# A language-model layer on eight cores: products of w_in moved ahead of the embeddings, codes of group 0 ahead of scales and statistics

## The chip, the cores and the metric

The kernel runs on the 8 cores of one Trainium2 chip, every core with its own 256 tokens and with the whole of the weights. The cores do not speak to each other. The metric is the device time in microseconds (us) of the slowest core. Three executions took 186.88, 188.20 and 188.17 us, a median of 188.17 us.

## The reference, cut to what matters

```python
h = E[x] @ P.T                                     # embedding, 512 columns
n = layernorm(h)
q, k, v, a, g = split(n @ w_in.T, 5)               # 16 heads of 32
q = q * rsqrt(mean(q*q, per head) + eps)
k = tanh(k);  a = clip(sigmoid(a + 2), 0.6, 0.9995);  u = k * v
mem = in chunks of 64: prefix = cumprod(a); prefix * (state + cumsum(u / max(prefix, 1e-6)))
h = h + (sigmoid(g) * (q * mem) + (1 - sigmoid(g)) * v) @ w_out.T
n = layernorm(h)
gate, up, down = 4-bit codes * scales per 32 inputs     # each 512 x 4096
h = h + (gelu(n @ gate.T) * (n @ up.T)) @ down.T
```

## The kernel before, in words

A core holds two token tiles of 128 (t = 0, 1). Five engines each have their own list of instructions, written out by hand, and run it in order; semaphores tie the lists together. So an instruction that waits holds up everything behind it on its engine, and this case is about the order of these lists in the first 60 us.

**Weights folded with P.** Since h = E[x] P^T, the product n @ w_in^T is taken as embedding times (w_in P)^T. `fold(i)` (line 479) makes on TensorE one of ten pieces of w_in P, four matmul pairs each (line 485), as soon as piece i of w_in has landed and a bank is free, which it is once `copy_wc(i-2)` on ScalarE (line 317) has copied the piece before the last one out of it. The pieces are, in order, q for two halves of the heads ("units" 0 and 1), then a, k, v of unit 0, a, k, v of unit 1, g of both.

**Embeddings.** GpSimd issues two indirect gathers (line 259), one for each tile; `turn_emb(t)` (line 463) transposes what came, ScalarE copies it (`copy_emb`, line 305), `make_h(t)` (line 467) multiplies by P and leaves h in a bank. VectorE takes the statistics of h (`first_stats`, line 750), ScalarE the root (`first_std`), VectorE scales the embedding (`scale_emb`, line 756), TensorE transposes it again (`turn_embs`, line 477) and ScalarE copies it (`copy_embs`). Then `make_piece(i)` (line 493) gives the projections.

**Attention on VectorE.** `prefix`, `key_value`, `weigh_key_value`, `scan_memory`, `norm_q`, `query_memory`, `less_value`, `gate_memory`, `add_value` (lines 759 to 828) run for unit 0 on both tiles, and for unit 1 on each tile by itself. The three `add_value` raise `y_ready` to 1, 2 and 3; `project` (line 525) waits for them. `norm_q(u)` waits for `turn_rates(u)` of TensorE (line 518).

**Scales and codes.** The scales (768 KB, line 234) go by VectorE (`pmax`, line 903), a maximum over partitions on GpSimd (line 270), VectorE (`scale_factors`, line 719), ScalarE (line 404), VectorE (`scales_high`, `scales_low`) and a store to HBM, from which each of eight groups of FFN weights reads its own. Codes (`packed`, 384 KB a group) are unpacked on VectorE (`unpack_shift`, line 680, three instructions; `unpack_join`, line 690, two), converted on ScalarE (`convert(g, m)`, line 295), and multiplied by the scales on VectorE (lines 705 and 710).

**FFN.** 16 steps over 8 groups: gate and up products (line 546), then down products (line 571) two steps behind.

**SyncE's queue.** One queue carries all loads, in the order of lines 227 to 243. Two waits stand in it: for `rows_ready` (the row numbers of the gather, from VectorE) and for `pool_zero` (GpSimd has issued both gathers).

Of the kernel before, what the change touches and what calls it, by code (L numbers as in the profile page):

```python
# [34 lines left out]
GROUPS = 8  # L35
# [17 lines left out]
N_PIECES = len(PIECES)  # L53
# [39 lines left out]
def lm_layer(nc, ids, table, p_rows, w_in, w_out, all_scales, packed, scale_parts, out):  # L93
    with ExitStack() as ctx:
# [110 lines left out]
        def flat(ap):  # L205
            return ap.rearrange("p a b -> p (a b)")
# [11 lines left out]
        def _(sp):  # L218
            def load_w_in(j):
                sp.dma_start(flat(w_in_sb[:, j]), w_in[j]).then_inc(w_in_in[j], 16)  # L220
# [8 lines left out]
            load_w_in(0)  # L229

            sp.wait_ge(rows_ready, 1)
            load_w_in(1)
            sp.wait_ge(pool_zero, 1)
            sp.dma_start(flat(scales_sb), all_scales).then_inc(scales_in, 16)
            load_w_in(2)
            load_packed(0)
            load_w_in(3)
            load_packed(1)
            for j in range(4, N_PIECES):
                load_w_in(j)  # L240
# [42 lines left out]
        def _(act):  # L283
# [106 lines left out]
            copy_wc(0)  # L390
            copy_emb(0)
            copy_emb(1)
            first_std(0)
            first_std(1)
            copy_wc(1)
            copy_embs(0)
            copy_embs(1)
            square(0)
            copy_wc(2)
# [6 lines left out]
            copy_wc(3)  # L406
# [8 lines left out]
            rates(0)  # L415
# [3 lines left out]
            convert(0, 0)  # L419
            copy_wc(6)  # L420
            decay(1)
            rates(1)
            copy_wc(7)
            key(1)
            value(1)
# [5 lines left out]
            convert(0, 1)  # L431
            nc.scalar.activation(warm[:, 2:3], bias[:, 0:1], ACT.Sqrt)
            second_std(0)
            second_norm(0)
            x2_high(0)
            convert(0, 2)
            convert(1, 0)
# [6 lines left out]
            for s in range(STEPS):  # L444
                g = s // 2 + 1
                ffn_gelu(s)
                if s % 2 == 0 and g < GROUPS:
                    convert(g, 1)
                ffn_high(s)
                if s % 2 == 0 and g < GROUPS:  # L450
                    convert(g, 2)
                if s % 2 == 1 and g + 1 < GROUPS:
                    convert(g + 1, 0)

        @block.tensor
        def _(pe):
# [138 lines left out]
            fold(0)  # L595
            turn_emb(0)
            pe.wait_ge(pt_copied, 1)
            turn_emb(1)
            make_h(0)
            make_h(1)  # L600
            fold(1)
            turn_embs(0)
            turn_embs(1)
            fold(2)
# [3 lines left out]
            fold(3)  # L608
            pe.wait_ge(mask_ready, 1)
            sum_squares(0)  # L610
            make_piece(2)
            sum_squares(1)
            fold(4)
# [6 lines left out]
            turn_rates(0)  # L620
            pe.wait_ge(a_sig, 1)
            make_piece(5)
            fold(7)
            pe.wait_ge(k_tanh, 1)
            make_piece(6)
            pe.wait_ge(v_copied, 1)
            make_piece(7)
            turn_rates(1)
            fold(8)
            fold(9)  # L630
# [37 lines left out]
        def _(dve):  # L668
# [228 lines left out]

            first_stats(0)
            first_stats(1)
            scale_emb(0)  # L900
# [3 lines left out]
            unpack_shift(0)  # L904
            scale_factors()
            unpack_join(0)
# [8 lines left out]
            norm_q(0)  # L915
            key_value(0, whole)
            weigh_key_value(0, whole)
            prefix(1)
            scan_memory(0, whole)
            query_memory(0, whole)  # L920
            less_value(0, whole)
            key_value(1, first_tile)
            weigh_key_value(1, first_tile)
            norm_q(1)
            scan_memory(1, first_tile)
            query_memory(1, first_tile)
            gate_memory(0, whole, 1)
            less_value(1, first_tile)
            add_value(0, whole)
            gate_memory(1, first_tile, 2)  # L930
            add_value(1, first_tile)
            key_value(1, second_tile)
            weigh_key_value(1, second_tile)
            scan_memory(1, second_tile)
            query_memory(1, second_tile)
            second_stats(0)
            second_variance(0)
            less_value(1, second_tile)
            norm_factors(0)
            gate_memory(1, second_tile, 3)  # L940
# [14 lines left out]
            for s in range(STEPS):  # L955
                g = s // 2 + 1
# [76 lines left out]
```

## Time and profile before

| | |
|---|---|
| profiled execution | 188.62 us |
| its span, slowest core (core 2) | 186.8 us |
| spans of the 8 cores | 181.1 to 186.8 us |
| PE busy | 175.6 us, 94% |
| DVE busy | 133.9 us, 72% |
| ACT busy | 89.6 us, 48% |
| chain that ended last | PE 86%, DVE 5%, DMA 5% |

PE is TensorE's matmul, PEld its load of weights, DVE VectorE, ACT ScalarE, POOL GpSimd, SP SyncE. All times count from a core's own first instruction. The profiled execution took 1.8 us more than the longest span. Matmuls overlap in a timeline, so the next group of matmuls starts a little before the one ahead of it is shown to end; starts are what to compare.

### The profile page before, as it was taken

Reading aid. Unit: us, or ns where it says so; the run is one execution under the profiler, and the core shown is the slowest. Engines: PE = TensorE matmul, PEld = TensorE weight load, DVE = VectorE, ACT = ScalarE, POOL = GpSimd, SP = SyncE. Lnnn points to the kernel's source line nnn. Section 1 sums busy time; section 2 is a strip of 40 time slices with the busy share of each in tenths; the row PEclk is TensorE's granted clock in tenths of the full one; section 3 lists DMA queues with packets and bytes.
Section 4 is the critical chain, followed back from the end, with each engine's and each line's share of the span. In section 5 each row is a group of like instructions: output and inputs, shape, how many; then the busy total and the mean of one; then the engine's idle time right before and its main releaser. Section 6 shows DMA issues by size and latency. Waiting matters only on the chain.

```text
span 186.8 us, 3221 instructions; the slowest of 8 cores (181.1 to 186.8 us)
## 1 busy us (share of the span) xinstructions
PE 175.6 (94%) x1352; PEld 139.5 (75%) x1352; DVE 133.9 (72%) x203; ACT 89.6 (48%) x110; POOL 10.0 (5%) x19
## 2 busy tenths in 40 slices
PE   6849999999978999999999999999999999999990
PEld 2435898887448997878878788787877878778760
DVE  4303999798798899999999779597597961711321
ACT  3111377946476983756727715744552572121100
POOL 4300102020000100101001001000100000000000
PEclk9996999999999999999999999999999999999999
DMA  5969999879000150703704400600600000000003
GB/s 55 250 160 311 341 339 332 330 206 208 0 5 0 26 146 12 228 16 84 171 1 147 111 0 11 161 0 0 168 4 0 4 0 0 0 4 0 0 0 116
DMA packets 4974, 18.43 MB, mean 99 GB/s; under 512 B 704, under 2 KB 960, under 8 KB 4832
## 3 DMA queue, kind: packets, MB, share of 16 engines
q1 hardware_dynamic: 3600, 11.01, 19.1%
q0 software_dynamic: 1360, 7.21, 16.5%
q8 instruction: 11, 0.18, 0.4%
q14 instruction: 3, 0.02, 0.1%
HBM read 16.91 MB, written 1.31 MB: 98 GB/s over the span
## 4 chain that ended last, share of the span: by engine, by line
PE 86%; DVE 5%; DMA 5%; issue 1%; POOL 1%; ACT 0%; DVEq 0%
PE ps L546 44%; PE ps L571 22%; PE ps L485 8%; DMA early<-table,rows 5%; PE ps L493 4%; PE ps L525 2%; PE ps L467 2%; DVE w L705 1%; DVE w L710 1%; PE ps L473 1%; PE ps L509 1%; DVE stats L841 1%; POOL early L259 1%; PE ps L500 0%; PE ps L518 0%
## 5 line engine op out<-in xcount | busy, mean ns | idle before, releaser
L546 PE MATMUL ps<-x2T,w 128*128 128x256 f16 (+1 forms) x480 | 43.5, 251 | 0.6 <-DVE w L710 0.6
L546 PE MATMUL ps<-x2T,early 128*128 128x256 f16 x384 | 43.2, 273 | 0.0
L546 PEld LDWEIGHTS ps<-x2T,w 128*128 128x128 f16 x480 | 39.0, 98 | 4.6 <-DVE w L710 0.8
L546 PEld LDWEIGHTS ps<-x2T,early 128*128 128x128 f16 x384 | 37.6, 98 | 4.3
L863 DVE SCALAR_TENSOR_TENSOR region<-region,undo,ps 128x512 f32<-128x512 f32 x16 | 11.9, 744 | 24.3 <-PE ps L546 24.3
L384 ACT ACTIVATE region<-region 128x512 f16<-128x512 f32 x16 | 10.1, 631 | 33.8 <-DVE region L863 33.8
L295 ACT ACTIVATE early<-codes 128x2048 f16<-128x2048 fp8e4 x12 | 22.7, 1895 | 0.0
L295 ACT ACTIVATE w<-codes 128x2048 f16<-128x2048 fp8e4 x12 | 22.7, 1902 | 0.0
L571 PE MATMUL ps<-w,region 128*128 128x256 f16 (+1 forms) x144 | 22.1, 308 | 0.0
L571 PE MATMUL ps<-early,region 128*128 128x256 f16 (+1 forms) x144 | 21.8, 308 | 0.0
L377 ACT ACTIVATE region<-ps,undo 128x512 f32<-128x512 f32 x16 | 10.9, 682 | 22.1 <-PE ps L546 22.1
L485 PE MATMUL ps<-early 128*128 128x256 f32 x80 | 19.7, 395 | 0.0
L571 PEld LDWEIGHTS ps<-w,region 128*128 128x128 f16 x144 | 14.1, 98 | 6.7
L571 PEld LDWEIGHTS ps<-early,region 128*128 128x128 f16 x144 | 14.1, 98 | 6.7
L485 PEld LDWEIGHTS ps<-early 128*128 128x128 f32 x80 | 15.6, 200 | 3.7 <-DVE early L895 0.8
L705 DVE TENSOR_TENSOR w<-w,scl 128x2048 f16<-128x2048 f16 x12 | 14.6, 1218 | 0.1
L710 DVE TENSOR_TENSOR early<-early,scl 128x2048 f16<-128x2048 f16 x12 | 14.6, 1216 | 0.0
L705 DVE TENSOR_TENSOR early<-early,scl 128x2048 f16<-128x2048 f16 x12 | 14.6, 1216 | 0.0
L710 DVE TENSOR_TENSOR w<-w,scl 128x2048 f16<-128x2048 f16 x12 | 14.6, 1215 | 0.0
L869 DVE TENSOR_TENSOR region<-region 128x512 f16<-128x512 f32 x16 | 10.9, 683 | 1.4 <-ACT region L384 1.4
L253 POOL DMA_DIRECT2D scl<-scale_parts x8 | 4.2, 520 | 97.4 <-DVE w L710 65.1
L493 PE MATMUL ps<-embs_t,wc 128*128 128x256 f32 x36 | 8.8, 381 | 0.0
(117 smaller groups left out, 142.6 us busy)
## 6 DMA issues: line engine op xcount, KB each, us to landing
scl<-scale_parts POOLq DMA_DIRECT2D x8, 768.0 KB, 5.9
early<-w_in SPq DMA_DIRECT2D x10, 512.0 KB, 12.7
packed_sb<-packed SPq DMA_DIRECT2D x8, 384.0 KB, 10.1
w_out_sb<-w_out SPq DMA_DIRECT2D x1, 1024.0 KB, 19.9
w<-all_scales SPq DMA_DIRECT2D x1, 768.0 KB, 9.8
scale_parts<-w POOLq DMA_DIRECT2D x1, 768.0 KB, 9.3
early<-p_rows SPq DMA_DIRECT2D x1, 256.0 KB, 4.6
out<-h SPq DMA_DIRECT2D x1, 256.0 KB, 2.0
```

Of the source, the lines that this page charges most:

```text
L253: nc.gpsimd.dma_start(scl[:, g % 2].rearrange("p s m w -> p (s m w)"), src)\
L295: nc.scalar.activation(slots[g % SLOTS][:, 1, m], src, ACT.Copy, scale=CODE_UNIT)\
L377: nc.scalar.activation(th[:, s % 2, :], ps[:, GATE_BANK + 2 * (s % 2), :], ACT.Gelu_apprx_tanh, scale=undo[:, 0:1]).then_inc(gelu_done, 1)
L384: nc.scalar.activation(inter[:, s % INTER_SLOTS, 0, :], th[:, s % 2, :], ACT.Copy).then_inc(inter_hi, 1)
L485: last = nc.tensor.matmul(ps[:, FOLD_BANK + i % 2, 0:UCP], pc[:, kt, :], w_in_sb[:, i, kt, :], start=(kt == 0), stop=(kt == KT - 1))
L493: last = nc.tensor.matmul(dst, wc[:, i % WC_SLOTS, c * P:(c + 1) * P], embs_t[:, :].rearrange("p (t s) -> p t s", t=TT), start=True, stop= ...
L546: last = nc.tensor.matmul(ps[:, GATE_BANK + 2 * b + m, i * TOK + first:i * TOK + first + count], w[:, ws, m, kt // 2, at:at + P], x2T[:, x ...
L571: last = nc.tensor.matmul(ps[:, bank, 0:count], inter[:, b, xs, at:at + P], w[:, ws, 2, i, col:col + count], start=(s == 0 and i == 0 and ...
L705: V_.tensor_tensor(by_half(slots[g % SLOTS][:, 0, m]), by_half(slots[g % SLOTS][:, 1, m]), scl[:, g % 2, 0, m, :].unsqueeze(1).broadcast_t ...
L710: V_.tensor_tensor(low, low, scl[:, g % 2, 1, m, :].unsqueeze(1).broadcast_to([P, 4, GW]), ALU.mult)\
L863: V_.scalar_tensor_tensor(th[:, b, :], th[:, b, :], undo[:, 1:2], ps[:, GATE_BANK + 2 * b + 1, :], ALU.mult, ALU.mult).then_inc(inter_read ...
L869: V_.tensor_tensor(inter[:, i, 1, :], th[:, s % 2, :], inter[:, i, 0, :], ALU.subtract)\
```

## The change

Only the order of instructions changes; no instruction is added or dropped.

- SyncE: piece 1 of w_in is loaded ahead of the wait for `rows_ready`, the codes of group 0 right behind that wait, and pieces 2 and 3 ahead of the scales; pieces 4 to 6 come ahead of the codes of group 1.
- TensorE: fold 1 ahead of the first transposition, fold 2 ahead of the second one, and each later fold earlier among the pieces.
- VectorE: the codes of group 0 are unpacked ahead of the first statistics; in the attention part, `norm_q` moves behind the scans and instructions of the two units alternate more.
- ScalarE: copies and conversions follow this order; the first conversion of group 0 comes ahead of `square(0)`, and one of group 1 ahead of the second norm.

```diff
 (SyncE)
             load_w_in(0)
-
+            load_w_in(1)
             sp.wait_ge(rows_ready, 1)
-            load_w_in(1)
+            load_packed(0)
+
             sp.wait_ge(pool_zero, 1)
+            load_w_in(2)
+            load_w_in(3)
             sp.dma_start(flat(scales_sb), all_scales).then_inc(scales_in, 16)
-            load_w_in(2)
-            load_packed(0)
-            load_w_in(3)
+            for j in range(4, 7):
+                load_w_in(j)
             load_packed(1)
-            for j in range(4, N_PIECES):
+            for j in range(7, N_PIECES):
                 load_w_in(j)
 (ScalarE)
             copy_wc(0)
+            copy_wc(1)
             copy_emb(0)
+            first_std(0)
+            copy_wc(2)
             copy_emb(1)
-            first_std(0)
             first_std(1)
-            copy_wc(1)
             copy_embs(0)
+            copy_wc(3)
             copy_embs(1)
+            convert(0, 0)
             square(0)
-            copy_wc(2)
             square(1)
...
-            copy_wc(3)
             query(0)
...
             decay(0)
-            rates(0)
             copy_wc(5)
             key(0)
             value(0)
-            convert(0, 0)
+            rates(0)
             copy_wc(6)
+            copy_wc(7)
             decay(1)
             rates(1)
-            copy_wc(7)
             key(1)
+            convert(0, 1)
             value(1)
...
-            convert(0, 1)
+            convert(0, 2)
             nc.scalar.activation(warm[:, 2:3], bias[:, 0:1], ACT.Sqrt)
+            convert(1, 0)
             second_std(0)
             second_norm(0)
             x2_high(0)
-            convert(0, 2)
-            convert(1, 0)
+            convert(1, 1)
             second_std(1)
...
-                if s % 2 == 0 and g < GROUPS:
+                if s % 2 == 0 and 1 < g < GROUPS:
                     convert(g, 1)
 (TensorE)
             fold(0)
+            fold(1)
             turn_emb(0)
             pe.wait_ge(pt_copied, 1)
+            make_h(0)
+            fold(2)
             turn_emb(1)
-            make_h(0)
             make_h(1)
-            fold(1)
             turn_embs(0)
+            fold(3)
             turn_embs(1)
-            fold(2)
             pe.wait_ge(embs_copied, TT)
             make_piece(0)
             make_piece(1)
-            fold(3)
+            make_piece(2)
+            fold(4)
             pe.wait_ge(mask_ready, 1)
             sum_squares(0)
-            make_piece(2)
             sum_squares(1)
-            fold(4)
             fold(5)
...
             make_piece(4)
             fold(6)
-            turn_rates(0)
+            fold(7)
             pe.wait_ge(a_sig, 1)
             make_piece(5)
-            fold(7)
+            turn_rates(0)
             pe.wait_ge(k_tanh, 1)
             make_piece(6)
+            fold(8)
             pe.wait_ge(v_copied, 1)
             make_piece(7)
+            fold(9)
             turn_rates(1)
-            fold(8)
-            fold(9)
 (VectorE)
+            unpack(0)
             first_stats(0)
+            scale_emb(0)
             first_stats(1)
-            scale_emb(0)
             scale_emb(1)
...
-            unpack_shift(0)
             scale_factors()
-            unpack_join(0)
             undo_factors()
...
             prefix(0)
-            norm_q(0)
             key_value(0, whole)
             weigh_key_value(0, whole)
+            scan_memory(0, whole)
             prefix(1)
-            scan_memory(0, whole)
+            norm_q(0)
             query_memory(0, whole)
-            less_value(0, whole)
             key_value(1, first_tile)
             weigh_key_value(1, first_tile)
+            less_value(0, whole)
+            scan_memory(1, first_tile)
             norm_q(1)
-            scan_memory(1, first_tile)
+            gate_memory(0, whole, 1)
             query_memory(1, first_tile)
-            gate_memory(0, whole, 1)
+            add_value(0, whole)
             less_value(1, first_tile)
-            add_value(0, whole)
+            key_value(1, second_tile)
             gate_memory(1, first_tile, 2)
+            weigh_key_value(1, second_tile)
             add_value(1, first_tile)
-            key_value(1, second_tile)
-            weigh_key_value(1, second_tile)
             scan_memory(1, second_tile)
             query_memory(1, second_tile)
+            less_value(1, second_tile)
             second_stats(0)
             second_variance(0)
-            less_value(1, second_tile)
+            gate_memory(1, second_tile, 3)
             norm_factors(0)
-            gate_memory(1, second_tile, 3)
             add_value(1, second_tile)
```

## Rows read from the trace of the kernel before

**Rows 1.** View of spans and granted clock of all cores

```profile
core 1: 186.7 us, clock 0.982
...
core 7: 184.8 us, clock 1.000
```

**Rows 2.** Chain that ended last, core 2; columns: start us, us, what

```profile
5.30 8.71 DMA early<-table,rows
...
17.64 1.73 PE ps L485 x8
```

**Rows 3.** Timeline of TensorE, core 1: start us, us, engine line op [idle before]

```profile
11.53 0.33 PE L463 MATMUL ps<-ident,early 128*128 128x128 f32 x1 [2.25 <-DMA early<-table,rows]
14.94 0.44 PE L463 MATMUL ps<-ident,early 128*128 128x128 f32 x1 [3.08 <-DMA early<-table,rows]
15.18 3.62 PE L467 MATMUL ps<-early,emb_t 128*128 128x512 f32 x4
...
22.99 1.89 PE L493 MATMUL ps<-embs_t,wc 128*128 128x256 f32 x8
...
48.12 5.38 PE L525 MATMUL ps<-w_out_sb,region 128*128 128x512 f32 x12
```

**Rows 4.** Timeline of TensorE, core 7, same columns

```profile
14.63 0.30 PE L463 MATMUL ps<-ident,early 128*128 128x128 f32 x1 [2.31 <-DMA early<-table,rows]
...
46.14 5.38 PE L525 MATMUL ps<-w_out_sb,region 128*128 128x512 f32 x12
```

**Rows 5.** Issue of the scales (core 1); us to landing (last), cores 1, 7

```profile
6.39 0.33 SPq L234 DMA_DIRECT2D w<-all_scales  x1
...
w<-all_scales SPq DMA_DIRECT2D x1, 768.0 KB, 11.4
...
w<-all_scales SPq DMA_DIRECT2D x1, 768.0 KB, 11.5
```

**Rows 6.** Busy time by stretch (PEclk, DMA share, GB/s last): core 1 twice, core 7

```profile
10.00:12.00 2.00, 0.33 (x1) 0.14 (x1) 0.00 (x0) 0.10 (x1) 0.00 (x0) 1.00 0.97 35
14.00:16.00 2.00, 1.06 (x2) 0.60 (x3) 0.00 (x0) 0.28 (x1) 0.00 (x0) 0.50 0.96 285
...
14.00:16.00 2.00, 1.37 (x4) 0.74 (x5) 0.17 (x1) 0.28 (x1) 0.00 (x0) 1.00 0.89 269
```

**Rows 7.** Timeline of VectorE, core 2

```profile
19.36 1.75 DVE L903 TENSOR_REDUCE pmax<-w 128x3 f32<-128x1536 f32 x1
21.02 0.55 DVE L680 TENSOR_SCALAR codes<-packed_sb 128x768 uint32<-128x768 uint32 x1
...
22.42 0.16 DVE L719 TENSOR_SCALAR p<-gmax 128x3 f32<-128x3 f32 x1
...
23.31 0.95 DVE L690 SCALAR_TENSOR_TENSOR codes<-packed_sb,codes 128x768 uint32<-128x768 uint32 x1
...
31.94 0.17 DVE L767 TENSOR_SCALAR region<-region 128x8 f32<-128x8 f32 x1
...
35.12 0.69 DVE L762 TENSOR_TENSOR region<-region,ps 128x512 f32<-128x512 f32 x1 [1.15 <-PE ps L518]
...
44.75 0.69 DVE L823 TENSOR_TENSOR region<-region 128x512 f32<-128x512 f32 x1 [0.52 <-ACT region L428]
...
45.70 0.69 DVE L828 TENSOR_TENSOR region<-region 128x512 f32<-128x512 f32 x1
...
46.75 0.42 DVE L828 TENSOR_TENSOR region<-region 128x256 f32<-128x256 f32 x1
```

**Rows 8.** Timeline of ScalarE, core 2

```profile
11.38 0.38 ACT L317 ACTIVATE wc<-ps 128x256 f32<-128x256 f32 x1 [3.78 <-PE ps L485]
11.66 0.27 ACT L305 ACTIVATE emb_t<-ps 128x128 f32<-128x128 f32 x1
```

**Rows 9.** Timeline of TensorE, core 2

```profile
58.74 1.51 PE L546 MATMUL ps<-x2T,w 128*128 128x128 f16 x24 [0.63 <-DVE w L710]
```

**Rows 10.** Page's costliest groups: xcount | busy us, mean ns

```profile
L295 ACT ACTIVATE w<-codes 128x2048 f16<-128x2048 fp8e4 x12 | 22.7, 1902 | 0.0
```

## The prediction

> **What bounds the kernel now.** I read the spans of all cores first: the metric is the slowest core, and the cores differ by 5.7 us though all do the same work. Cores 1 and 7 stand for the late ones [rows 1]; core 2, the one of the page, behaves like core 1. Then the chain of waits: on core 2 it passes through the gathered embeddings for 8.71 us [rows 2], and from there on TensorE runs almost without a gap. So a core's end is the landing of its second gather plus a nearly fixed amount of work.
>
> TensorE's timeline on core 1 shows the gap itself: 2.25 us idle for the first gather and 3.08 us for the second, which ends at 14.94 [rows 3]. Core 7 waits 2.31 us for the second [rows 4]. These holes can be filled with folds: one takes 1.73 us at 2.4 GHz [rows 2]. That is what a gain could come from.
>
> Why the gathers are late decides whether the filling works, because the folds need loads too. Piece 2 of w_in stands behind the same stretch of DMA. On core 1 the scales were issued at 6.39 and took 11.4 us to land, to 17.8; on core 7 11.5, to 17.9 [rows 5]. Between 10 and 12 us core 1's DMA engines were busy 0.97 of the time and moved 35 GB/s; from 14 us 285 GB/s [rows 6]. So it isn't the amount in the queue: the engines are held while the gathers come in, and whatever is queued lands some 3 us after them. The Trainium skill, page "DMA: Bandwidth & Descriptors", section "Latency and other measured facts", gives an HBM access as 0.2 us on average and 2 us at high load; the 35 GB/s agrees in kind.
>
> **The change part by part: loads.** Piece 1 moves ahead of a wait, but the queue is already full behind piece 0: 0 us. Its fold stands in the first hole of core 1: free there. The codes and piece 2 now come before the scales: 384 + 512 KB in place of 768 KB, 128 KB more at 285 GB/s [rows 6], 0.4 us. Piece 2 lands at 18.2 on core 1 and 18.4 on core 7 (0.5 us at 269 GB/s). The scales come after one more piece, 1280 KB behind piece 2, about 4.3 us later, near 22.5, still ahead of their first reader, `pmax`; codes of group 1 and pieces 4 to 6 follow in the order in which they are used, and the folds that need them start after 27. GpSimd's gathers are issued by another queue and aren't passed by anything.
>
> **The new wait.** Fold 2 is ahead of the second transposition in TensorE's list, so `turn_emb(1)`, whose embedding landed at 14.9, waits for piece 2 at 18.2. On core 1: fold 2 to 19.95; transposition 0.33 [rows 3], the copy of fold 2 and the copy of the embedding 0.38 and 0.27 [rows 8], hand-overs 0.05 to 0.2 each, together 1.0; `make_h(1)` 0.9, half of what each of the two in 3.62 took at 1.2 GHz [rows 3, 6]. So h of tile 1 is ready at 21.8 (before, about 18.8). From there to `pmax` VectorE and ScalarE need 1.72 (17.64 to 19.36 [rows 2, 7]): `pmax` starts at 23.5. In general, 5.3 us after piece 2; core 7: 23.7.
>
> **Unpacking ahead of the statistics** is 1.40 us for the three shifts (21.02 to 22.42) and at most 2 x 0.95 for the joins, 3.3 us of VectorE [rows 7]. The codes land over 1 us before piece 2, whose 512 KB take 1.8 at 285 GB/s, so near 17; unpacking ends by 20.3, statistics and scaling of tile 0 by 21.8, when h of tile 1 comes. Cost 0, bound 1.2 if the codes land with piece 2. Behind `pmax` the removal gives nothing: the shifts ran while GpSimd made the maximum, and the joins from 23.31 while ScalarE scaled. These waits are what is late next. From `pmax` to `prefix(0)` it was 12.58 (19.36 to 31.94 [rows 7]); I take 12.4, bounds 9.4 and 12.6.
>
> **Attention on VectorE.** Before, `prefix(0)` to the end of the first `add_value` (`y_ready` 1) was 31.94 to 46.39, 14.45. The new order removes the waits of 1.15 and 0.52 [rows 7], one instruction of some 0.35 moves behind it, and about 0.15 of hand-overs disappear: 12.3. `y_ready` 2, before 15.23 after the start (47.17), becomes 14.0, since two instructions of the second tile now stand ahead of it. So y1 = `pmax` + 24.7 and y2 = `pmax` + 26.4: core 1, 48.2 and 49.9; core 7, 48.4 and 50.1.
>
> **TensorE to the same place.** The pieces start once `embs_t` is copied: `pmax` + 1.25 = 24.75, against 22.99 before [rows 3]. One fold more is then done, so `project(0,0)` follows 48.12 - 22.99 - 1.73 = 23.4 later: 48.15, with y1 at 48.2. The second `project` starts at 49.95 (y2 49.9) against 48.12 + 1.72 = 49.84: +0.1 on core 1. Core 7: 50.1 against 46.14 + 1.72 = 47.86 [rows 4]: +2.3, as it loses more by waiting for piece 2.
>
> **Tail.** `gate_memory` of the last tile moves off VectorE's path from `norm_factors` to the first scaled weights, 0.42 for one like it [rows 7]; TensorE's wait of 0.63 for them [rows 9] becomes 0.2: -0.4, bounds -0.63 and 0. Conversions of 1.9 us [rows 10] move into ScalarE's waits: the one before `square(0)` ends near 26.6, and sums of squares come behind fold 4, near 29; cost 0, and up to 1.9 if that cover is gone. The one before `second_std(0)` fits the idle time that was there. The FFN is unchanged and bound by TensorE.
>
> **The clock.** Core 1 was granted 0.50 (1.2 GHz) from 14 to 16, after its waits; core 7, with the shorter one, 1.00 [rows 6]. In the new order core 1 idles from about 13 to 18.2, longer than either. At 1.2 GHz fold 2, the transposition and `make_h(1)` (1.73, 0.33, 0.9) would take 2.9 us more at the most; at 2.4 GHz, 0. I take 0.8: the wait is nearest core 1's, but busy work stands closer before it, and the fall need not cover all three. The Trainium skill, page "TensorE: Matmul & The Clock Gate", section "What's actually happening", says that the throttled clock is the default and that activity releases it. By that rule nearly the full 2.9 would be paid, which is the second rival.
>
> **Sum**, against the profiled execution's 188.62 (0.45 over the median of 188.17; 1.8 over the longest span): core 1, 186.7 + 0.1 - 0.4 = 186.4; core 7, 184.8 + 2.3 - 0.4 = 186.7; with 0.8 for the clock 187.5; with 1.8 around it **189.3**. An early core loses most (its `make_h(1)` now waits for folds and copies), but had 5 us to give.
>
> **The rivals.**
> 1. *Forecast*, 189.3, own range 187.4 to 190.0: filling the hole is paid back by the later statistics. Chance 0.45.
> 2. *Slower*: the half clock after the longer wait, at fold 2, 1.5 to 2.9 us instead of 0.8; it decides from about 1.6. With 2.4: 186.7 + 2.4 + 1.8 = **190.9**. For it: core 1's 0.50. Against: core 7's 1.00. Three late cores each draw, and the worst counts. Chance 0.38.
> 3. *Faster*: the gathers and so piece 2 land earlier, since smaller loads instead of the scales follow them. Each us takes one off the late cores; with piece 2 at 15.2 instead of 18.4, 186.7 - 3.2 + 1.8 = 185.3, say **185.5**. For it: core 7's and core 1's late times come from the stall alone. Against: the engines stalled with little of the scales moved. Chance 0.17.
>
> That the change does nothing, because both versions only shift the same stall, gives 188.2 and lies in the first.
>
> **How the numbers follow.** A measurement of this kernel can tell about 1%, 1.9 us. Faster by over 1% (under 186.3) is rival 3: 0.17. Slower by over 1% (over 190.05) is rival 2: 0.38. Within: 0.45. The range reaches from well into rival 3, 186.0, to the point of rival 2 and a little over, 191.3.
>
> **What would show it.** Right: TensorE waits at fold 2 for `w_in`, not at `turn_emb(1)` for the gather; `pmax` starts 5.3 us after piece 2's landing and 12.4 before `prefix(0)`; the waits before `norm_q(0)` and before the unit-0 `gate_memory` are gone; `project` starts within 0.2 us of `y_ready`; early cores get 1 to 2 us longer. Wrong: piece 2 on the late cores before 16, or after 20; no wait at fold 2; VectorE idle between `prefix(0)` and y1; a clock of 1.00 on all cores in 18 to 22 (then rival 2 falls).

## The result and the profile after

| | before | after |
|---|---|---|
| median | 188.11 us (4 runs) | 203.31 us (4 runs: 190.92, 191.46, 215.17, 215.81) |
| profiled execution | 188.62 us | 190.92 us |
| longest span | 186.8 us | 189.1 us |
| TensorE's first piece, first `project`, core 1 | 22.99, 48.12 [rows 3] | 27.46, 50.97 |

In the two runs at 215 a pair of cores ran at a mean granted clock of about 0.85, and ratios are taken from the other, undisturbed executions alone. A ratio is the median of a kernel over that of the kernel before, run beside it on the same chip, with a 95% interval in brackets. It is **1.0179 [1.0103, 1.0255]**: the change is slower by about 3 us, under 2% but clear of the interval. A second set gave 1.0158 [1.0135, 1.0182].

The spans of all cores (us, mean granted clock) show that the late cores became later and the early ones did not:

```profile
core 0: 181.4 us, clock 1.000
core 1: 189.1 us, clock 0.982
...
core 3: 187.7 us, clock 0.982
```

TensorE's timeline on core 1 (start us, us, engine line op [idle before <- releaser]; fold is L488, transposition L466, `make_h` L470, piece L496, `project` L528):

```profile
8.10 3.72 PE L488 MATMUL ps<-early 128*128 128x256 f32 x16 [0.23 <-DVE early L898]
12.51 0.33 PE L466 MATMUL ps<-ident,early 128*128 128x128 f32 x1 [0.68 <-DMA early<-table,rows]
13.29 1.10 PE L470 MATMUL ps<-early,emb_t 128*128 128x512 f32 x2 [0.46 <-ACT emb_t L307]
18.67 3.78 PE L488 MATMUL ps<-early 128*128 128x256 f32 x8 [4.28 <-DMA early<-w_in]
22.25 0.42 PE L466 MATMUL ps<-ident,early 128*128 128x128 f32 x1
23.09 1.81 PE L470 MATMUL ps<-early,emb_t 128*128 128x512 f32 x2 [0.43 <-ACT emb_t L307]
...
27.46 2.86 PE L496 MATMUL ps<-embs_t,wc 128*128 128x256 f32 x12 [0.37 <-ACT embs_t L312]
...
50.97 5.39 PE L528 MATMUL ps<-w_out_sb,region 128*128 128x512 f32 x12
...
62.71 1.51 PE L549 MATMUL ps<-x2T,w 128*128 128x128 f16 x24 [0.16 <-DVE w L713]
```

Folds 0 and 1 fill the first hole, as meant. The second hole is now 4.28 us in front of fold 2, and the wait is for piece 2 of w_in. Behind it fold 2 takes 3.58 from start to start, about twice the 1.73 [rows 2], and `make_h(1)` 1.81 in place of the 1.10 of `make_h(0)` three rows above. The busy time by stretch, core 1, shows why (after the busy times of PE, PEld, DVE, ACT and POOL come granted clock, DMA share, GB/s):

```profile
14.00:16.00 2.00, 0.39 (x1) 0.00 (x0) 2.00 (x4) 0.00 (x0) 0.00 (x0) 1.00 0.58 193
...
18.00:20.00 2.00, 1.33 (x3) 1.15 (x4) 0.00 (x0) 0.00 (x0) 0.00 (x0) 0.50 1.01 368
...
22.00:24.00 2.00, 1.57 (x4) 0.55 (x3) 0.00 (x0) 0.55 (x2) 0.00 (x0) 0.50 0.99 355
```

TensorE was idle from 14.4 to 18.67; from 18 to 24 it is at 1.2 GHz. VectorE, core 1 (unpacking L683, statistics L753, `pmax` L907, `prefix` L770, `add_value` L831):

```profile
12.71 0.56 DVE L683 TENSOR_SCALAR codes<-packed_sb 128x768 uint32<-128x768 uint32 x1 [4.67 <-DMA packed_sb<-packed]
...
15.86 0.69 DVE L753 BATCH_NORM_STATS2 stats<-ps 128x6 f32<-128x512 f32 x1
...
24.94 0.70 DVE L753 BATCH_NORM_STATS2 stats<-ps 128x6 f32<-128x512 f32 x1 [7.32 <-PE ps L470]
...
26.62 1.75 DVE L907 TENSOR_REDUCE pmax<-w 128x3 f32<-128x1536 f32 x1
...
37.97 0.17 DVE L770 TENSOR_SCALAR region<-region 128x8 f32<-128x8 f32 x1
...
49.19 0.69 DVE L826 TENSOR_TENSOR region<-region 128x512 f32<-128x512 f32 x1 [0.22 <-ACT region L431]
...
50.13 0.69 DVE L831 TENSOR_TENSOR region<-region 128x512 f32<-128x512 f32 x1
...
52.08 0.42 DVE L831 TENSOR_TENSOR region<-region 128x256 f32<-128x256 f32 x1
```

The statistics of tile 1 wait 7.32 us for TensorE. Everything behind moves with them.

### The profile page after: what moved, and what is told of

Its sections match the earlier page's. It is cut to its first block, busy times and chain, and to the rows that moved or that the text cites. A ratio compares the mean times of both kernels' runs of the same rounds, so it can differ in the third digit from the quotient of the medians.

```text
span 189.1 us, 3221 instructions; the slowest of 8 cores (181.3 to 189.1 us)
## 1 busy us (share of the span) xinstructions
PE 176.6 (93%) x1352; PEld 139.5 (74%) x1352; DVE 133.6 (71%) x203; ACT 89.8 (47%) x110; POOL 9.5 (5%) x19
## 4 chain that ended last, share of the span: by engine, by line
PE 84%; DMA 6%; DVE 5%; POOL 1%; ACT 1%; issue 1%; DVEq 0%
PE ps L549 43%; PE ps L574 22%; PE ps L488 8%; DMA early<-w_in 6%; PE ps L496 4%; PE ps L528 2%; DVE w L708 1%; DVE w L713 1%; POOL early L261 1%; PE ps L470 1%; PE ps L476 1%; PE ps L512 1%; DVE stats L844 1%; PE ps L503 0%; PE ps L521 0%
## 5 line engine op out<-in xcount | busy, mean ns | idle before, releaser
L488 PE MATMUL ps<-early 128*128 128x256 f32 x80 | 20.7, 409 | 4.5 <-DMA early<-w_in 4.3
L297 ACT ACTIVATE early<-codes 128x2048 f16<-128x2048 fp8e4 x12 | 22.7, 1895 | 0.0
L488 PEld LDWEIGHTS ps<-early 128*128 128x128 f32 x80 | 15.9, 204 | 8.6 <-DMA early<-w_in 5.1
L319 ACT ACTIVATE wc<-ps 128x256 f32<-128x256 f32 x10 | 3.8, 383 | 12.6 <-PE ps L488 12.6
L496 PE MATMUL ps<-embs_t,wc 128*128 128x256 f32 x36 | 8.9, 382 | 0.4 <-ACT embs_t L312 0.4
```

The costliest lines, as they stand in the source:

```text
L297: nc.scalar.activation(slots[g % SLOTS][:, 1, m], src, ACT.Copy, scale=CODE_UNIT)\
L319: nc.scalar.activation(wc[:, i % WC_SLOTS, :], ps[:, FOLD_BANK + i % 2, 0:UCP], ACT.Copy)\
L488: last = nc.tensor.matmul(ps[:, FOLD_BANK + i % 2, 0:UCP], pc[:, kt, :], w_in_sb[:, i, kt, :], start=(kt == 0), stop=(kt == KT - 1))
L496: last = nc.tensor.matmul(dst, wc[:, i % WC_SLOTS, c * P:(c + 1) * P], embs_t[:, :].rearrange("p (t s) -> p t s", t=TT), start=True, stop= ...
```

## Experiments

From the first piece on, TensorE's new order takes 23.51 us to the first `project` where no clock change falls in between (27.46 to 50.97 here; before 25.13, with one fold more [rows 3]). The same 23.51 stands on the undisturbed cores of the experiments that keep this order, except one core of the last run of 4 (23.98). So the start of the first piece is the number to compare.

### 1. Fill the wait ahead of fold 2

```diff
             make_h(0)
+            keep_warm(12)
             fold(2)
```

> The changed kernel with 12 matmuls on zeros (2.6 us at 2.4 GHz) between make_h(0) and fold 2, which only keep TensorE busy. Theory A with the clock as a large term: late cores run fold 2, the second transposition and make_h(1) at 2.4 GHz, 2.5 to 2.9 us less, 187.5 to 189 us; early cores lose up to 2 us, which does not show. If the clock were no term: 190.5 to 191.5 us, and the wait for piece 2 alone would be the cause.

The four runs took 214.4 to 215.3, each with pairs of cores at a granted clock of 0.81 (experiment 9), so the time says nothing. Cores 2, 3, 6 and 7 of the profile were undisturbed: 183.7 to 186.7 us. TensorE, core 2:

```profile
14.23 2.75 PE L462 MATMUL ps<-zeros 128*128 128x512 f16 x12
17.91 1.99 PE L488 MATMUL ps<-early 128*128 128x256 f32 x8 [0.92 <-DMA early<-w_in]
19.74 0.27 PE L466 MATMUL ps<-ident,early 128*128 128x128 f32 x1
20.55 1.12 PE L470 MATMUL ps<-early,emb_t 128*128 128x512 f32 x2 [0.53 <-ACT emb_t L307]
...
24.22 2.86 PE L496 MATMUL ps<-embs_t,wc 128*128 128x256 f32 x12 [0.37 <-ACT embs_t L312]
```

From fold 2's start to the first piece it is 6.31 us, in the change on core 1 8.79 (18.67 to 27.46). The wait for piece 2 is still there; what went is the half clock, **2.5 us**. The change itself has the control: its early core 0 hardly waits for piece 2, is granted 1.00 throughout, and takes 6.31 as well:

```profile
13.45 1.99 PE L488 MATMUL ps<-early 128*128 128x256 f32 x8 [0.62 <-DMA early<-w_in]
...
19.76 2.86 PE L496 MATMUL ps<-embs_t,wc 128*128 128x256 f32 x12 [0.37 <-ACT embs_t L312]
```

In the change the four late cores (1, 3, 4, 6) take 8.10 to 8.82 for this stretch and the four early ones 6.31 to 6.61; here the four undisturbed cores take 6.20 to 6.31. Their spans, up to 186.7, are those of the kernel before, 186.8: without the half clock the change would be about level with it, not ahead. That is read from one profile in which the other four cores were at 0.81; no undisturbed time of this kernel was measured.

### 2. The loads of before under the new order

Change with SyncE's list of before:

```diff
             load_w_in(0)
-            load_w_in(1)
             sp.wait_ge(rows_ready, 1)
-            load_packed(0)
+            load_w_in(1)
             sp.wait_ge(pool_zero, 1)
+            sp.dma_start(flat(scales_sb), all_scales)
             load_w_in(2)
+            load_packed(0)
...
```

> The changed kernel with the order of loads of the kernel before; all else as changed. Theory A: piece 2 lands behind the scales, fold 2 waits at least as long as in the changed kernel, 190.5 to 193 us. Rival B: the gathers land as early as before and the time goes back to 187.5 to 189 us.

The runs took 217.1 to 219.7, each with one or more pairs at 0.81. The undisturbed cores 2, 3, 6 and 7 of the profile took 188.1 to 191.7, core 3 with fold 2 waiting longer still and the first piece at 28.37:

```profile
18.87 3.78 PE L486 MATMUL ps<-early 128*128 128x256 f32 x8 [5.30 <-DMA early<-w_in]
```

With the new lists of the engines the old load order is no better: on this core piece 2 landed a microsecond later than in the change (fold 2 at 17.85 there), and on core 2, where fold 2 starts at 14.30, VectorE waits 7.79 us for the codes and `make_h(1)` 3.73 for the copy of the embedding, as in experiment 4. So taking back the loads alone does not take back the loss; what their order costs together with the new lists, experiment 4 shows.

### 3. Second transposition ahead of fold 2

```diff
             make_h(0)
-            fold(2)
             turn_emb(1)
             make_h(1)
+            fold(2)
```

ScalarE's copies follow; the second of the two runs adds `pe.wait_ge(wc_copied, 1)` ahead of fold 1.

> One part undone: fold 2 goes behind make_h(1), so the second transposition waits for its gather alone. Theory A (the wait of fold 2 for piece 2 of w_in, with the half clock behind it, holds the statistics): on a late core the transposition starts right after its gather, about 2 us before piece 2 lands, and the statistics of tile 1 some 4 to 5 us earlier than the 24.94 of the changed kernel's late core. 186.0 to 187.5 us, at or under the kernel before. Rival B (the new order of loads, which lets the gathers land later, is the cause): stays at 190 to 191.5.

> The changed kernel with fold 2 behind make_h(1) and with the same hole between folds 0 and 1. Theory A and C together: neither the wait for piece 2 ahead of the second transposition nor the clock of 0.81; 185 to 187.5 us, under the kernel before. Rival B (the new order of loads lets the gathers land later): 188 to 190. Rival D: 207 to 215.

The first took 212.9 to 215.4, with one or more pairs at 0.81 in each run, and says nothing on the time. The second took 188.21 to 190.20 undisturbed, a ratio of 1.0072 [1.0033, 1.0111]: theory A's 185 to 187.5 was not reached. The change with the same wait of fold 1, beside it on the same chip (experiment 9), took 189.43 to 190.68, 1.0119 [1.0086, 1.0153], so some 0.5% of the loss is gone. The second kernel's latest core, 6:

```profile
15.89 0.33 PE L466 MATMUL ps<-ident,early 128*128 128x128 f32 x1 [0.74 <-DMA early<-table,rows]
17.68 2.07 PE L470 MATMUL ps<-early,emb_t 128*128 128x512 f32 x2 [1.46 <-ACT emb_t L307]
19.54 3.62 PE L488 MATMUL ps<-early 128*128 128x256 f32 x8
...
25.94 2.86 PE L496 MATMUL ps<-embs_t,wc 128*128 128x256 f32 x12 [0.53 <-ACT embs_t L312]
```

No wait for piece 2 is left on this core, but the half clock is, and the second gather, at 15.9, is later than the 14.9 of before [rows 3].

### 4. Codes behind the gathers, and the unpacking back behind `pmax`

```diff
             sp.wait_ge(rows_ready, 1)
-            load_packed(0)
             sp.wait_ge(pool_zero, 1)
+            load_packed(0)
```

in the second kernel of 3; then, on top, VectorE:

```diff
-            unpack(0)
             first_stats(0)
...
+            unpack_shift(0)
             scale_factors()
+            unpack_join(0)
```

with `convert(0, 0)` back behind `value(0)`.

> Base: the run with the second transposition ahead of fold 2 and a wait of fold 1 for the copy of fold 0 (median 189.75, gathers landing on average at 12.0 and 13.8 us, on its latest core at 13.3 and 15.9). One edit more: the codes of group 0 are loaded behind the wait for `pool_zero`, so behind both gathers, in place of ahead of it. Theory A (the codes, queued ahead of the gathers, push them back): the mean landings go back to about 10.1 and 12.2 as in the kernel before, the latest cores get their second embedding 1 to 2 us earlier, and the time falls to 187.3 to 188.6, since from the second gather on the work is the same. Rival B (the gathers are late for another reason, such as piece 1 ahead of the wait for the row numbers, which stays): the landings stay near 12.0 and 13.8 and the time at 189.3 to 190.2. Theory C on the clock (a hole between folds 0 and 1 keeps it from 0.81 in most executions) expects at most 3 of 10 executions above 205 us.

> The run with the codes of group 0 loaded behind the gathers, and in it the unpacking of group 0 moved back behind `pmax` as in the kernel before, with its first conversion behind `value(0)`. Theory: in that run the late core's first statistics waited until 19.26 for the unpacking, `make_h(1)` waited 4.64 us for the copy of the embedding behind it, and `pmax` came at 24.5 though the scales had landed at 21. Without it `make_h(1)` follows its transposition within 1 us, `pmax` starts when the scales land, 20.6 to 21.2 on late cores, 3 us earlier, `prefix(0)` 12.5 after that, and undisturbed executions take 187.0 to 188.8 in place of 191. Rival: TensorE and the loads behind the scales set the end, and it stays at 190 to 191.

The first half of theory A held: the median time from issue to landing of a core's two gathers (last column) was 8.6 on core 1 before, 10.0 on core 1 of the change, and on the late core 4 here 8.4; in that order:

```profile
early<-table,rows POOLq DMA_INDIRECT x2, 8.6
```

```profile
early<-table,rows POOLq DMA_INDIRECT x2, 10.0
```

```profile
early<-table,rows POOLq DMA_INDIRECT x2, 8.4
```

The mean landings over the cores went back from 12.0 and 13.8 in the base to 10.0 and 12.2. The time did not follow: 1.0112 [1.0054, 1.0169]. Core 4, VectorE and then TensorE:

```profile
16.11 0.56 DVE L683 TENSOR_SCALAR codes<-packed_sb 128x768 uint32<-128x768 uint32 x1 [8.01 <-DMA packed_sb<-packed]
...
19.26 0.69 DVE L753 BATCH_NORM_STATS2 stats<-ps 128x6 f32<-128x512 f32 x1
...
24.50 1.75 DVE L907 TENSOR_REDUCE pmax<-w 128x3 f32<-128x1536 f32 x1
...
20.71 2.07 PE L469 MATMUL ps<-early,emb_t 128*128 128x512 f32 x2 [4.64 <-ACT emb_t L306]
```

VectorE waits 8.01 us for the codes with the statistics of tile 0 queued behind; ScalarE's root of these stands ahead of the second embedding's copy, and TensorE waits 4.64 for that. With the unpacking back, the undisturbed runs took 187.64 to 189.03, ratio 1.0003 [0.9966, 1.0040]. Core 2, VectorE:

```profile
14.38 0.70 DVE L753 BATCH_NORM_STATS2 stats<-ps 128x6 f32<-128x512 f32 x1 [6.38 <-PE ps L469]
...
21.66 1.75 DVE L906 TENSOR_REDUCE pmax<-w 128x3 f32<-128x1536 f32 x1 [2.88 <-DMA w<-all_scales]
```

`pmax` now waits for the scales alone, as expected, and the two kernels differ by 1.1%, each against the kernel before on its own chip: unpacking ahead of the statistics is free only while something later than it holds them. With the second transposition, the codes and the unpacking taken back, the whole loss is gone; fold 1 early, pieces 2 and 3 ahead of the scales and the attention order are still in this kernel and bring no gain that shows.

### 5. The early folds back, the rest of the change kept

```diff
             fold(0)
-            fold(1)
             turn_emb(0)
             pe.wait_ge(pt_copied, 1)
             make_h(0)
-            fold(2)
             turn_emb(1)
             make_h(1)
+            fold(1)
+            fold(2)
```

> The changed kernel with folds 1 and 2 moved back behind `make_h(1)` on TensorE, and ScalarE's copies in that order; loads, unpacking, attention and conversions stay those of the change. Theory D (folds done ahead of the embeddings are what makes pairs of cores fall to 0.81): a quarter of the executions or less above 205 us, as with the kernel before, against 5 of 8 of the change. Rival (the later part of the change, from the loads on, does it): half or more. Undisturbed: the second transposition no longer waits for piece 2 of w_in, but one fold more stands behind the embeddings and fold 2 still waits for piece 2; late cores get h of tile 1 about 2 us after their second gather (16.6 at the latest), so their statistics 4 us earlier, while `pmax` waits for the scales at 22 to 22.7 in place of 26.6: time 188.5 to 190.2, against 191.3 of the change.

The time is a miss: 190.25 to 191.98 undisturbed, 1.0144 [1.0090, 1.0198], nearly all of the loss. TensorE, core 7:

```profile
19.63 5.19 PE L488 MATMUL ps<-early 128*128 128x256 f32 x16
24.66 0.27 PE L480 MATMUL ps<-ident,early 128*128 128x128 f32 x1
...
27.30 2.86 PE L496 MATMUL ps<-embs_t,wc 128*128 128x256 f32 x12 [0.53 <-ACT embs_t L312]
```

The two folds take 5.03 from start to start, against 2 x 1.73 at 2.4 GHz [rows 2], and the first piece starts as late as in the change: the folds, moved out of the waiting time, now stand on the path, still partly at 1.2 GHz.

### 6. Hold the loads until the embeddings have landed

Kernel before, SyncE:

```diff
             sp.wait_ge(pool_zero, 1)
+            for t in range(TT):
+                sp.wait_ge(emb_in[t], 16)
             sp.dma_start(flat(scales_sb), all_scales)
```

> The kernel before with one wait more on SyncE's list: the scales and all later loads are issued only when both embeddings have landed. Theory A (what is queued with the gathers delays them): the late cores get their second embedding 1 us or more earlier than the 14 to 14.8 of before, the spans of late cores shrink and lie closer to the early ones; the scales land about 2.3 us after the issue, so `pmax` starts no later; time 185.5 to 187.5. Rival B (the stall of the late cores is a matter of all cores' gathers and not of the loads behind them): embeddings land as before, at 14 to 14.8 on late cores; the scales land 2 to 4 us after that, no earlier than 17.6, piece 2 near 19 to 20 as before; time 188 to 189.

Theory A held on the landings: the second gather is there by 11.3 on every core. On the time it failed: 189.21 to 190.82 undisturbed, 1.0063 [1.0029, 1.0096]. TensorE, late core 3:

```profile
10.87 0.78 PE L465 MATMUL ps<-ident,early 128*128 128x128 f32 x2 [0.88 <-DMA early<-table,rows]
...
19.99 3.78 PE L487 MATMUL ps<-early 128*128 128x256 f32 x8 [4.25 <-DMA early<-w_in]
23.56 2.77 PE L495 MATMUL ps<-embs_t,wc 128*128 128x256 f32 x8
```

TensorE has the second gather 4 us earlier than core 1 before [rows 3] and gives this back: it waits for piece 2, and then runs at half clock.

### 7. The attention order alone, and with fold 1 early

Kernel before with VectorE's list from `prefix(0)` to the last `add_value` as in the change (run twice); then also `fold(1)` ahead of `turn_emb(0)`, with the wait of 3.

> The kernel before with one thing of the change alone: VectorE's order from `prefix(0)` to the last `add_value`, the reordered attention with `gate_memory` of the last tile ahead of `norm_factors`. Loads, folds, conversions are those of before. The prediction's step: from `prefix(0)` to `y_ready` 1 12.3 us in place of 14.45, to `y_ready` 2 14.0 in place of 15.23, TensorE's wait for the first scaled weights 0.2 in place of 0.6, and the time lower by 0.4 only, since TensorE, not VectorE, sets when the first `project` starts: 187.4 to 188.1. Rival: VectorE's end of attention sets the end on the slowest core, then the time falls by 1.5 to 2 us, to 186.2 to 186.8. Second rival: without the earlier folds `turn_rates` and ScalarE's `rates` come too late for this order, `norm_q` still waits, and the time is 188.0 to 188.6.

> The kernel before with VectorE's attention order alone, the same kernel as in the run that gave a ratio of 0.996 [0.992, 1.0]. If the gain is the tail wait of TensorE for the first scaled weights (0.63 down to 0.17, 0.46 us of 188), the ratio is 0.996 to 0.998; if it is noise, 0.999 to 1.001. Share of executions above 205 us as with the kernel before.

> The kernel before with the two parts of the change that cost nothing so far: fold 1 ahead of the first transposition (piece 1 loaded ahead of the wait for the row numbers, a wait of fold 1 for the copy of fold 0), and VectorE's attention order with `gate_memory` of the last tile ahead of `norm_factors`. Loads of scales and codes and the unpacking are those of before. Theory: TensorE does one fold of 1.73 us less behind the gathers, VectorE follows since its attention now needs 12.3 to 13 from `prefix(0)` to `y_ready` 1: undisturbed executions 186.0 to 187.2, ratio 0.990 to 0.995. Rival: the scales' chain on VectorE and ScalarE sets `prefix(0)` and the pieces of TensorE wait for nothing earlier: 187.3 to 188. On the clock: the run with fold 1 early fell to 0.81 from 22 us in 3 of 4 executions; if that came from the denser work of TensorE after the gathers, it falls here as often.

The attention order alone gave 0.9960 [0.9920, 1.0000] and 0.9976 [0.9943, 1.0008], about 0.3%, at the edge of what the intervals can tell from nothing. VectorE and TensorE, core 6 of the first:

```profile
45.84 0.69 DVE L823 TENSOR_TENSOR region<-region 128x512 f32<-128x512 f32 x1 [2.19 <-ACT region L428]
...
59.36 1.51 PE L546 MATMUL ps<-x2T,w 128*128 128x128 f16 x24 [0.17 <-DVE w L710]
```

VectorE gains its 2 us and then waits 2.19 for the gate, whose product TensorE makes last; what is kept is the shorter wait for the scaled weights, 0.17 against 0.63 [rows 9]. With fold 1 early as well the ratio is 0.9975 [0.9931, 1.0019], from the four undisturbed executions of 14: its late core 1 starts the first piece at 22.07, only 0.9 earlier than before, as fold 2 waits for piece 2 and runs at half clock.

### 8. The half clock taken from the kernel before

```diff
             pe.wait_ge(pt_copied, 1)
+            keep_warm(12)
             turn_emb(1)
```

with the attention order of 7.

> The kernel before with VectorE's attention order of the change, and with twelve matmuls on zeros (0.23 us each at 2.4 GHz, 2.75 together) between the two transpositions of the embeddings, where TensorE of a late core waits for the second gather; their products are never read. In the kernel before the late core's two `make_h` took 3.62 us and fold 1 2.62 behind that wait, at 1.2 GHz. Theory: on late cores the wait stays, make_h takes 1.9 and fold 1 1.9, fold 2 then starts when piece 2 lands at 19.2, 2 us earlier than 21.27; the first piece starts 2 us earlier, the late spans fall from 186.7 to about 184.5; early cores, which don't wait, get up to 2.75 us longer, from 181 to 184; time 185.8 to 186.6, ratio 0.986 to 0.992. Rival (the half clock hides behind piece 2 and the scales anyway): late cores as in the runs with the attention order alone, 187.4 to 188, ratio 0.996 to 0.998. Second rival: the matmuls on zeros delay cores of middle lateness by their full length and the time rises over 188.4.

The median is **186.43 us, 0.9908 [0.9874, 0.9943]**: under both kernels, by under 1% of the kernel before but clear of the interval, and inside the theory's range. In the profiled execution all eight cores show a clock of 1.000, and the longest span is 184.4. Core 1:

```profile
10.48 2.75 PE L459 MATMUL ps<-zeros 128*128 128x512 f16 x12
13.72 0.33 PE L463 MATMUL ps<-ident,early 128*128 128x128 f32 x1 [0.48 <-DMA early<-table,rows]
13.89 1.88 PE L467 MATMUL ps<-early,emb_t 128*128 128x512 f32 x4
...
20.76 1.89 PE L493 MATMUL ps<-embs_t,wc 128*128 128x256 f32 x8
```

The two `make_h` take 1.88 in place of 3.62 [rows 3], and the first piece starts 2.2 us earlier. An earlier gather is not the reason: core 7, whose second transposition starts at 14.55, about when core 1's did before, starts the first piece at 20.62. The attention order has its part in the 0.9908, some 0.3% by experiment 7; the matmuls on zeros were not run without it.

### 9. What brings the clock to 0.81

The change again; the change with a wait of fold 1 for the copy of fold 0, called the hole below (twice); the kernel before with fold 1 early, without and with that wait; the kernel before with fold 0 made twice.

```diff
             fold(0)
+            pe.wait_ge(wc_copied, 1)
             fold(1)
```

> The changed kernel itself, unaltered, beside the kernel before on the same chip as the next run. Theory C (folds 0 and 1 without a hole, on both cores of a pair, bring TensorE's clock down to 0.81 from about 12.5 us): at least half of its executions stand above 205 us with pairs of cores at a mean clock of 0.85, against a quarter or less of the kernel before. Rival (chance and chip alone): the same share as the kernel before. Undisturbed executions: 190.5 to 191.8.

> The changed kernel with only the hole of about 0.6 us between folds 0 and 1. Theory C: no core at 0.81 in any execution, and what is left is the wait of fold 2 with the clock of 0.50 behind it, 190 to 192 us as in the changed kernel's executions without 0.81. Rival D: 207 to 216 in at least a part of the executions.

> The changed kernel with a wait of fold 1 for the copy of fold 0, about 0.47 us without matmuls between the two. Theory C: well under half of the executions above 205 us, at most 3 of 10, fewer than of the changed kernel on the same chip. Rival: the same share as without the wait, since the fall comes from what follows at 20 us and later, as in the run that had fold 1 early with this wait. Undisturbed executions: 189.5 to 191.

> The kernel before with one part of the change alone: piece 1 of w_in loaded ahead of the wait for the row numbers and fold 1 ahead of the first transposition. Theory A: fold 1 fills a hole, 1.73 us less after the second gather on late cores, 186.0 to 187.0 us. Rival B: the load of piece 1 pushes the gathers back by 1 to 2 us as in the changed kernel, 187.5 to 189 us.

> The kernel before with piece 1 loaded early and fold 1 ahead of the first transposition, as in the run that took 212 us with a granted clock of 0.81 from about 12.5 to 173 us on pairs of cores; but fold 1 now waits until fold 0 has been copied, a hole of about 0.6 us between them. Theory C (two folds without a hole, on both cores of a pair at once, bring the clock down to 0.81): no core at 0.81, 186 to 187.5 us. Rival D (the early load, or fold 1 ahead of the embedding as such): again 207 to 213 us on some pairs.

> The kernel before, loads and order unchanged, but fold 0 is made twice in a row (the same eight matmuls again into the same bank), so that TensorE runs 3.6 us of these products without a hole before the first embedding. Theory C: pairs of cores at 0.81 from about 12.5 us, 207 to 213 us. Rival D (loads or order are needed): no 0.81; 1.7 us more of work in a hole of TensorE, 188 to 189 us.

Executions above 205 us, each with one or more pairs of cores at a mean clock near 0.85 or below; in the profiled ones the clock stood at 0.81 for some 160 us:

| kernel | executions | kernel before beside it |
|---|---|---|
| change, its two sets | 2 of 4, 5 of 8 | 0 of 4, 2 of 23 |
| change with the hole, two sets | 1 of 5, 5 of 7 | 2 of 13, 2 of 23 |
| before with fold 1 early; with the hole; fold 0 twice | 4 of 4; 3 of 4; 3 of 5 | 0 of 7; 2 of 13 |
| runs of 1 to 3 | 4 of 4, 4 of 4, 5 of 5, 2 of 10 | 0 of 7, 2 of 13 |
| runs of 4; fold 1 early with attention | 5 of 8, 7 of 13; 10 of 14 | 6 of 23, 2 of 23 |
| no fold early (5, 6, 7, 8) | 1 of 7, 5 of 13, 3 of 12, 2 of 12, 0 of 8 | 0 of 17, 6 of 23, 0 of 13 |

The hole is not what decides: the change's first set with it spoke for it (1 of 5), but fold 1 early fell with it in 3 of 4, and the change's second set, beside the change itself, in 5 of 7. On the same chip, kernels with fold 1 early or fold 0 twice mostly fall more often than the kernel before beside them (4 of 4 against 0 of 7, 10 of 14 against 2 of 23), though not all (1 of 5 and 2 of 10 against 2 of 13). Without early folds the share is 0 of 8 to 5 of 13; that experiment 5's 1 of 7 is lower than the change's 5 of 8 is not shown, since the two ran on different chips, and the kernel before had 0 of 17 on the one and 2 of 23 on the other. So that early folds raise the share is likely but not shown, and why one pair falls and another does not stays open. The undisturbed executions tell little: 187.41 for fold 1 early with the hole, 187.60 and 187.78 for fold 0 twice, beside a median of 188.17 before.

## Why the prediction was wrong, point by point

- **The clock**, a term of 0.8 in the sum out of a possible 2.9, is the step that failed: it measured 2.7. Core 1 paid 1.85 on fold 2 and 0.84 on transposition and `make_h(1)`; experiment 1 removes 2.5. It was "nearest core 1's" wait, and core 1 had been at 0.50 [rows 6]; the discount for busy work ahead had no row. The rest of that sum holds: the first `project` was forecast at 48.15 and came at 50.97, 2.8 later, of which 2.7 are this term, while a later start of fold 2 (+0.5), a shorter way from `pmax` to the first piece (-0.4) and the stretch to `project` (+0.1) nearly cancel. With 2.7, core 1's own sum is 186.4 + 2.7 + 1.8 = 190.9, and the undisturbed profiled run took 190.92. That rival 2 names the same 190.9 is in part luck: it put 2.4 on core 7's sum, and core 7 was an early core in this run (182.7), so that its +2.3 was not put to the test. The rule that the prediction cites from the Trainium skill, page "TensorE: Matmul & The Clock Gate", section "What's actually happening", would have paid nearly 2.9; the trace, with 0.50 from 18 to 24, agrees.
- **The median** of 203.31 has a second part, pairs of cores at 0.81, for which the sum had no term; the three executions of the kernel before showed no sign of it. Without it the two runs stand at 190.92, just inside the range of 186.0 to 191.3, and 191.46, just above it.
- **"Gathers aren't passed by anything"** was wrong: with the codes queued ahead of them core 1's second gather landed at 16.6, before at 14.8; with the codes behind them the mean landings go back (experiment 4), and with the loads held back the late cores have theirs by 11.3 (experiment 6). It cost nothing in the change, where piece 2 comes later still. The Trainium skill, page "DMA: Bandwidth & Descriptors", section "SWDGE vs HWDGE vs iDMA", says that GpSimd's and SyncE's transfers sit in different queues of one DMA engine, which serves them in turn. The 10.0, 8.6 and 6.7 us from issue to landing on core 1 (change, before, experiment 6) agree.
- **Loads**: piece 2 was due at 18.2 and came by 18.67; the scales were due near 22.5 and came at 22.7, before `pmax`, which did not wait for them. Right, though 1280 KB at the 285 GB/s cited are 4.6 us and not the 4.3 of the sum. The codes, due near 17, landed at 12.7.
- **New wait**: right in place, fold 2 for w_in; `pmax` started 8.0 after piece 2 instead of 5.3, by the half clock.
- **Unpacking**, cost 0: right in the change, since tile 1 comes 7 us later. Experiment 4 shows the limit: it costs 1.1% once the codes are loaded behind the gathers.
- **`pmax` to `prefix(0)`** took 11.35, forecast 12.4. **Attention** took 12.85 to y1 and 14.53 to y2, forecast 12.3 and 14.0; the waits of 1.15 and 0.52 went to none and 0.22. **First piece to `project`**: 23.51, forecast 23.4. **Tail**: TensorE's wait went from 0.63 to 0.16, forecast -0.4.
- **Early cores** were to get 1 to 2 us longer; cores 0 and 2 took 181.4 and 181.3, hardly more than the 181.1 of before's earliest core.
- The bound "cost up to 1.9 if that cover is gone" for the first conversion was not tested by itself.

## What to carry to other kernels

Work that is moved into a wait has its own loads to wait for; look at what lands last there, and price the instructions behind a TensorE wait at 1.2 GHz when the same wait already shows 0.50 in the profile. Here, filling such a wait with matmuls that need no data gave more than filling it with the real ones, because the clock then stayed up for what is on the path. An earlier gather was worth nothing while the next load of the queue set the start.

## What the hardware showed unexpectedly

TensorE's granted clock has a third level, 0.81. Core 0 of the run with the unpacking moved back, busy time by stretch:

```profile
30.00:32.00 2.00, 2.00 (x11) 1.77 (x10) 2.00 (x5) 2.00 (x5) 0.76 (x1) 1.00 0.93 322
32.00:34.00 2.00, 2.00 (x10) 1.68 (x9) 1.86 (x5) 2.00 (x2) 0.00 (x0) 0.81 0.97 338
```

It came to both cores of a pair (0 and 1, 2 and 3, and so on), mostly to one or two pairs, in one profile to all four. In the profiles it began at about 12, 22, 32 or 36 us, during or just behind folds, which are much of TensorE's work there, and ended some 160 us later with TensorE as busy as before. It cost 22 to 26 us in most executions and up to 32. The Trainium skill, page "TensorE: Matmul & The Clock Gate", section "Seeing it yourself", has a limiter at 13/16 that takes a whole die once three of its cores run dense matmuls and holds while the load lasts. The level agrees; here it took pairs, and both pairs of a die only in some executions, and it let go under load.
